# Moving one of five weight sums (T6) from VectorE to GpSimd in a Strassen-like matmul with fused norms

## The edit

The function t6 moves from VectorE's program to GpSimd's. On VectorE it stood in the fourth step (M4) after T1; on GpSimd it stands in the fourth step after the issue of the next b12 and of the extra weights, ahead of that step's loads and stores of tiles. It waits there for T3, for b11, and in a chunk's first step for the store of b12. The next load of b11 and the product M6 wait for GpSimd's semaphore.

```diff
--- before.py
+++ after.py
@@ -268,9 +268,9 @@
             "pe_S pe_y pe_st pe_f pe_p pe_x pe_cat pe_tr")
         a_S, a_y, a_q, a_st, a_m2, a_s, a_X, a_Y, a_V, a_ge, a_xt, a_c, a_d, a_fin, a_ln, a_lv, a_wt = sems(
             "a_S a_y a_q a_st a_m2 a_s a_X a_Y a_V a_ge a_xt a_c a_d a_fin a_ln a_lv a_wt")
-        (v_ch, v_y, v_q, v_var, v_f, v_n, v_i, v_t3, v_t7, v_t4, v_t1, v_t6, v_e, v_x, v_bn, v_g1, v_gg, v_c,
+        (v_ch, v_y, v_q, v_var, v_f, v_n, v_i, v_t3, v_t7, v_t4, v_t1, g_t6, v_e, v_x, v_bn, v_g1, v_gg, v_c,
          v_nb, v_fin) = sems(
-            "v_ch v_y v_q v_var v_f v_n v_i v_t3 v_t7 v_t4 v_t1 v_t6 v_e v_x v_bn v_g1 v_gg v_c v_nb v_fin")
+            "v_ch v_y v_q v_var v_f v_n v_i v_t3 v_t7 v_t4 v_t1 g_t6 v_e v_x v_bn v_g1 v_gg v_c v_nb v_fin")
 
         def ublk(h, b, n=1):
             return R[h][:, b * TT:(b + n) * TT]
@@ -423,7 +423,7 @@
                         if m in (M5, M2):
                             T.wait_ge(w_sem(v, name), 16 * w_loads(v, name))
                         else:
-                            T.wait_ge({M3: v_t3, M7: v_t7, M4: v_t4, M1: v_t1, M6: v_t6}[m], v + 1)
+                            T.wait_ge({M3: v_t3, M7: v_t7, M4: v_t4, M1: v_t1, M6: g_t6}[m], v + 1)
                     with_cat = first and m in CATC
                     if with_cat and i == 0 and m == M5:
                         T.wait_ge(v_cat, 1)
@@ -645,11 +645,6 @@
                 stored(v, "b22")
                 B = BUF[v]
                 V.tensor_sub(Wp[B["b22"]][:, :], Wp[B["b11"]][:, :], Wp[B["b22"]][:, :]).then_inc(v_t1, 1)
-
-            def t6(v):
-                stored(v, "b12")
-                B = BUF[v]
-                V.tensor_add(Wp[B["b12"]][:, :], Wp[B["b11"]][:, :], Wp[B["b12"]][:, :]).then_inc(v_t6, 1)
 
             def z_free(v, b, th):
                 u = UNIT[v, b]
@@ -885,8 +880,6 @@
                     if v and fresh:
                         t4(v)
                     t1(v)
-                if lead and m == M4:
-                    t6(v)
                 for x in NORM.get(p, []):
                     norm(*x)
                 if m != M5:
@@ -1102,7 +1095,7 @@
             if v:
                 eng.wait_ge(pe_p, p_done(v - 1, {"b22": M3, "b12": M7, "b21": M1, "b11": M2}[name]))
                 if name == "b11":
-                    eng.wait_ge(v_t6, v)
+                    eng.wait_ge(g_t6, v)
                     if v - 1 in FRESH:
                         eng.wait_ge(d_st[QUAD["b11"]], 16 * (FRESH.index(v - 1) + 1))
 
@@ -1132,6 +1125,14 @@
                         if n:
                             G.wait_ge(pe_x, 4 * n)
                         G.dma_start(out=Eq[:, :], in_=ext_d.ap()[CH[v], 1, :, :]).then_inc(d_eq, 16)
+
+            def t6(v):
+                G.wait_ge(v_t3, v + 1)
+                G.wait_ge(w_sem(v, "b11"), 16 * w_loads(v, "b11"))
+                if v in FRESH:
+                    G.wait_ge(d_st[QUAD["b12"]], 16 * (FRESH.index(v) + 1))
+                B = BUF[v]
+                G.tensor_add(Wp[B["b12"]][:, :], Wp[B["b11"]][:, :], Wp[B["b12"]][:, :]).then_inc(g_t6, 1)
 
             def drains(p):
                 if p + 1 in DRAIN:
@@ -1172,6 +1173,7 @@
                         w_load(v + 1, "b12")
                         if v:
                             e_load(v + 1)
+                        t6(v)
                     elif m == M2:
                         w_load(v + 1, "b21")
                     elif m == M6:
```

## The program it belongs to

```python
# u: (2, 8192, 4096); K: a convolution kernel of length 4096 from a 64-state S4 model
y = irfft(rfft(u, n=2*L) * rfft(K, n=2*L), n=2*L)[..., :L] + D[0] * u
x = layernorm(u + y)
base_out = einsum('bsi,oi->bso', x, W) + b            # W: 4096 x 4096
gates = softmax(einsum('bsi,ei->bse', x, Wr))         # 4 experts
proj_r = einsum('bsi,eri->bser', x, A)                # rank 8
lora_mix = einsum('bse,bseo->bso', gates * 2.0, einsum('bser,eor->bseo', proj_r, Bm))
out = layernorm(x + base_out + lora_mix)
```

## The kernel as it stood

| | |
|---|---|
| median of 3 runs | 1169.72 us (1165.05 to 1178.13) |
| profiled execution | 1176.16 us, span 1175.1 us on the slowest core (1140.6 to 1175.1) |
| TensorE busy | 1026.3 us (87%) |
| VectorE busy | 755.3 us (64%) |
| ScalarE busy | 310.1 us (26%) |
| GpSimd busy | 154.8 us (13%), all but two small fills in issues of DMAs |
| TensorE's waits for T4 (line 641) | 22.6 us in 5 waits |
| TensorE's waits for T1 (line 647) | 5.6 us in 3 waits |
| ScalarE's normalising (line 1006) | 77.6 us busy, 178.7 us idle before it, of which 178.5 for zin loads |

### Its profile

The page is one execution under the profiler, slowest core; times in us unless marked ns, Lnnn a source line. Parts: engine busy times, 40 slices in busy tenths (PEclk is TensorE's granted clock), DMA queues, the critical chain, the costliest instruction groups (busy, mean ns, idle before and its releaser), DMA issues.

```text
span 1175.1 us, 23287 instructions; the slowest of 8 cores (1140.6 to 1175.1 us)
## 1 busy us (share of the span) xinstructions
PE 1026.3 (87%) x8851; PEld 824.0 (70%) x8851; DVE 755.3 (64%) x816; ACT 310.1 (26%) x499; POOL 154.8 (13%) x293
## 2 busy tenths in 40 slices
PE   5899968849799999969899678999789979999991
PEld 4434657738688888858458466778678867888880
DVE  2479579855445554546338875547998767778673
ACT  1438710000000001002562025663212221222204
POOL 4000000000000000001000112212322232233200
PEclk9999999879899999979999889999999999999995
DMA  9993594898797979769633885658879976889928
GB/s 153 181 167 115 117 239 108 154 214 188 144 228 135 241 132 235 183 199 213 169 117 122 167 240 153 198 184 248 241 241 270 271 251 211 250 252 281 281 89 286
DMA packets 58363, 231.10 MB, mean 197 GB/s; under 512 B 7632, under 2 KB 24208, under 8 KB 39824
## 3 DMA queue, kind: packets, MB, share of 16 engines
q0 software_dynamic: 26256, 90.49, 40.2%
q1 hardware_dynamic: 32000, 139.13, 35.9%
HBM read 202.62 MB, written 79.69 MB: 240 GB/s over the span
## 4 chain that ended last, share of the span: by engine, by line
PE 59%; DMA 20%; DVE 9%; issue 8%; ACT 2%; POOL 0%; SPq 0%; DVEq 0%; ACTq 0%; POOLq 0%
PE ps L433 44%; DMA zin<-zscr 6%; DMA wscr<-Wp 5%; DMA Eb<-ext 3%; DMA Wp<-wscr 3%; DMA Wp<-w 2%; PE ps L354 2%; PE ps L445 1%; PE ps L360 1%; DVE R L586 1%; DVE R L588 1%; PE ps L364 1%; PE ps L363 1%; PE ps L366 1%; PE ps L362 1%
## 5 line engine op out<-in xcount | busy, mean ns | idle before, releaser
L433 PE MATMUL ps<-Wp,R 128*128 128x256 bf16 x4096 | 501.3, 278 | 44.6 <-DVE Wp L641 22.6
L433 PEld LDWEIGHTS ps<-Wp,R 128*128 128x128 bf16 x4096 | 405.4, 100 | 109.4 <-issue 54.8
L433 PE MATMUL ps<-Wp,XZ 128*128 128x256 bf16 x1536 | 180.1, 273 | 8.9 <-DVE Wp L647 5.6
L433 PE MATMUL ps<-Wp,X 128*128 128x256 bf16 x1536 | 178.8, 272 | 0.3 <-DVE acc L680 0.3
L433 PEld LDWEIGHTS ps<-Wp,XZ 128*128 128x128 bf16 x1536 | 149.8, 98 | 31.2 <-issue 13.1
L1085 ACT COPY acc<-ps 128x512 f32<-128x512 f32 x84 | 48.8, 581 | 464.4 <-PE ps L433 396.6
L433 PEld LDWEIGHTS ps<-Wp,X 128*128 128x128 bf16 x1536 | 149.1, 98 | 20.4 <-issue 3.0
L1006 ACT ACTIVATE ost<-zin,rs 128x512 f32<-128x512 bf16 x96 | 77.6, 812 | 178.7 <-DMA zin<-zscr 178.5
L641 DVE TENSOR_TENSOR Wp<-Wp 128x4096 bf16<-128x4096 bf16 x28 | 64.1, 2290 | 55.9 <-DMA wscr<-Wp 34.6
L1147 POOL DMA_DIRECT2D zin<-zscr x96 | 51.8, 539 | 331.6 <-ACT ost L1006 326.2
L704 DVE BATCH_NORM_STATS2 bn<-XZ 128x6 f32<-128x512 bf16 x128 | 82.3, 685 | 7.3 <-DVE XZ L689 0.9
(11 more groups left out here) (210 smaller groups left out, 1007.8 us busy)
## 6 DMA issues: line engine op xcount, KB each, us to landing
Wp<-wscr SPq DMA_DIRECT2D x80, 1024.0 KB, 8.4
Wp<-w POOLq DMA_DIRECT2D x32, 1024.0 KB, 11.2
wscr<-Wp SPq DMA_DIRECT2D x32, 1024.0 KB, 11.1
o<-ost POOLq DMA_DIRECT2D x96, 256.0 KB, 6.8
R<-u POOLq DMA_DIRECT2D x32, 512.0 KB, 25.9
zscr<-XZ SPq DMA_DIRECT2D x48, 256.0 KB, 5.5
zin<-zscr POOLq DMA_DIRECT2D x96, 128.0 KB, 6.0
o<-R SPq DMA_DIRECT2D x16, 512.0 KB, 8.1
```

Of the source, the lines that this page charges most:

```text
L433: x = T.matmul(bank[:, 256 * i:256 * (i + 1)], lhsT, W[:, 256 * j:256 * (j + 1)], start=j == 0, stop=last)
```

## Measured

The edit cost 6.1% of the run time.

The changed kernel takes 1240.38 us (median of 4 runs, 1236.98 to 1240.93) beside 1173.93 us for the kernel before: a ratio of 1.061, with a 95% interval of 1.055 to 1.066; the medians differ by 66 us. Some executions run in a slower state, with a lower granted clock on one die; a ratio and its interval are of the fast executions alone, a median is of all, which puts it up to 5 us higher. The profiled execution has a span of 1235.9 us on its slowest core (1213.4 to 1235.9).

A forecast was written before the change was run, and what follows sets the result against it. TensorE was taken to bound the kernel where stored blocks are written, in the last 500 us. Terms: 1170 - 10 + 56 + 15 = 1231, taken as 1222 since chains' buffers recover part; range 1175 to 1290 us.

The forecast's parts named there:

- VectorE's relief is worth 10 us: VectorE loses 28 sums of 2.28 us, 64 us of busy time; 10 us in all credited, where normalising fills VectorE.
- GpSimd takes three to four times VectorE's 2.28 us, so 8 us: GpSimd gains 28 sums that no row prices; each was assumed at three to four times VectorE's 2.28, so 8 us.
- The pause in GpSimd's tile loads costs 56 us: GpSimd's sum delays zin loads by 5 us per step, making ScalarE's copies late; 14 steps lose 4 us each: 56.
- the chain: GpSimd's zin loads wait for ScalarE to finish earlier tiles: 3.7 us per tile beside 3.9 between products; 56 us loss forecast.
- Disturbance in SBUF makes T6 late, 15 us: Sum starts near the fourth product, wanted three later; if both engines' SBUF reads disturb each other, late: 15 us over all steps.

## Review

### Why the prediction was right in size and wrong in its main step

The change makes the kernel 66 us slower, at 1240.38 us beside 1173.93 (ratio 1.061, 1.055 to 1.066); 1222 was forecast, with a range of 1175 to 1290 and a chance of 0.75 for slower.

**The main cause.** T6 is the weight sum that moved; VectorE still forms T3, T7, T4 and T1. While GpSimd forms T6 (8 us), a VectorE sum whose operands both lie in SBUF waits for its end, and the product behind it waits on TensorE. In the changed kernel a T4 that started 0.26 us after a T6 took 10.0 us in place of 2.28, and TensorE stood still for 8.25 us. On the slowest core of each kernel the waits for T4 grew from 22.6 to 37.5 us and those for T7 from 12.1 to 31.7. In the mean of all cores TensorE stood idle for 37 us behind weight sums, counted only as far as these ran over their usual length, and for 0 before; the waits for T6 itself added 16. With all of the tile loads, normalising and stores left out of both kernels, so that no late tile load could play a part, the change still cost 93 us (1254.0 beside 1161.3), T7 took 4.72 us and T4 4.12 in the mean, and those 37 us were 67. The Trainium skill, on the page "SBUF — State Buffer", section "Who interferes with whom", says that a VectorE instruction with two SBUF inputs contends with a GpSimd one that reads SBUF, over a pair of SBUF ports that the two engines share, that this is an exclusive lock, and that the order of issue decides who blocks. On the lock the trace agrees: all eleven weight sums of VectorE that took over 3 us on the slowest core end 2.15 or 2.16 us after a T6 ends, about one operation's own length. The order can't be read from the recorded starts: one T7 that starts 0.95 us before a T6 took 11.1 us and still ended behind it.

**"VectorE's relief is worth 10 us": mis-sized.** With T6 left out on both engines the kernel took 1170.04 us, ratio 0.997 (0.992 to 1.003). The 64 us of VectorE time were off the path, as far as this resolves.

**"GpSimd takes three to four times VectorE's 2.28 us, so 8 us": right.** It took 7.95 us in the median and 8.17 in the mean, 3.5 times as long. The Trainium skill's page "GPSIMD Engine Reference", section "4.1 Engine selection", puts additions with two inputs at about twice VectorE's time; for these bf16 sums the measured 3.5 decides.

**"The pause in GpSimd's tile loads costs 56 us": the step that failed.** It was to be the main term. With only a pause of GpSimd in place of the sum from step 12 on, VectorE keeping T6, the kernel took 1191.35 us, ratio 1.017 (1.005 to 1.030), a third of the forecast 56 us; but that pause ended with a product and lasted 5.3 us in the mean of the steps, not 8, so it bounds the term only roughly. The term is not needed for a loss: some 15 of the 66 us arise in steps 0 to 11, where GpSimd moves no tiles (with T6 on GpSimd only from step 12 the kernel took 1225.27 us), and without the traffic the cost was higher, not lower. What share of the 51 us in the later steps the chain takes beside exclusion stays open; in them held-up sums kept TensorE idle for 15 us per core and T6 for 14.

**"Disturbance in SBUF makes T6 late, 15 us": near in size, but not where the loss lies.** T6 was late: TensorE waited 16 us for it in the mean of the cores and 20.6 on the slowest. Little of that is disturbance, since the 28 sums took 228.9 us where 28 of the median 7.95 make 222.7. (The fourth product, from which the prediction counted the room for T6, starts at 1058.2 us in its rows and not at 1058.9; 1058.9 is where GpSimd's issue of the extra weights ends.) And with M6 multiplying by the token block, so that it needed no T6, the kernel took 1247.93 us, no less than 1240.38. The costly disturbance hits VectorE's T4 and T7, which are wanted at once, and less T6, which has three products' time. The prediction treated exclusion as a small delay of GpSimd's sum, and never asked which VectorE operations would stand behind an operation of 8 us.

**The sum came out near for a wrong reason.** 56 us for the chain stood where most of exclusion belonged. That 1222 lies near 1240 is luck as far as this term goes: the number was inside the range, the ledger was not right.

### What to carry to other kernels

Before an elementwise sum moves to an idle GpSimd, list the VectorE operations with both inputs in SBUF that fall due while it runs: each can be held for the rest of GpSimd's operation (here some 8 us for work of 2.3), and the idle share of GpSimd says nothing of this. Look at the maximum duration of untouched operations, not only at the mean: a T4 of 2.29 us in the median and 10.0 at most is the sign of a lock. Cutting the long operation into pieces only moved the wait to the other engine here, where both are on a deadline (1251.33 us with eight pieces), and an engine that gets its work earlier can collide with something more urgent than before.

### What the runs showed of the hardware

- Exclusion is selective. VectorE operations that read PSUM and one SBUF tile, and the statistics that read one SBUF tile, kept their times beside GpSimd's sums: line 677 at 690 ns in the mean after the change and 691 before (line 682 there), the statistics at 685 ns in both. Of the larger operations only those with two SBUF inputs grew. One small operation with a single SBUF input grew as well: the tensor_scalar that adds epsilon to two variances (128x2 f32), 0.17 us in the median, took 7.1 to 7.5 us once on seven of the eight cores in the changed kernel without tile traffic, each time ending 0.03 us after a T6. On the slowest core:

```profile
L709 DVE TENSOR_SCALAR rs<-ag x8: 169/170/7156, 542.2 to 1228.9; 128x2 f32<-128x2 f32 x8
```

- It is mutual. GpSimd's sum took 7.90 us at least and 11.55 at most on the slowest core of the changed kernel; during the longest one two VectorE sums of 2.28 us ran to their end, and it ended 7.8 us after the second.
- A stop of TensorE cost more than its length. The stretches around a stop at 886.6 us in the changed kernel (start and end, length, then busy us of TensorE, its weight loads, VectorE, ScalarE and GpSimd with their operations, granted clock, DMA share, GB/s):

```profile
884.00:886.60 2.60, 2.60 (x25) 2.12 (x22) 2.60 (x2) 0.00 (x0) 2.60 (x2) 1.00 0.77 183
886.60:894.80 8.20, 0.03 (x1) 0.00 (x0) 8.20 (x2) 0.00 (x0) 7.05 (x3) 0.64 0.89 282
894.80:897.50 2.70, 2.62 (x13) 1.85 (x14) 2.70 (x3) 0.00 (x0) 0.00 (x0) 0.50 0.11 43
897.50:902.00 4.50, 4.50 (x36) 3.68 (x35) 4.50 (x4) 1.28 (x3) 0.00 (x0) 0.82 0.00 0
```

  The granted clock was 1.00 (2.4 GHz) while TensorE worked, 0.64 in the mean of the stop, and 0.50 (1.2 GHz) for the first 2.7 us after it, in which 13 matmuls were begun. Over the whole kernel the time at half clock grew by 54.5 us per core, and matmuls at a slower pace make up 16 of the 67 us.
